# First LayerNorm of a graph-attention and expert kernel folded into its weights and factors, and softmax denominators split once

### What is the reference?

```python
x = x + gnn(layernorm(x), adj)           # x 2048x512, layernorm: (x - m) / sqrt(v + eps), no gain or bias
x = x + ffn(layernorm(x))                # 8 experts, top 2 of them for each row

def gnn(x, adj):                         # 16 heads of 32
    seq = (x @ W_seq).reshape(N, H, DH)
    score1 = einsum('nhd,d->hn', seq, a1); score2 = einsum('nhd,d->hn', seq, a2)
    scores = leaky_relu(score1[:, :, None] + score2[:, None, :], 0.2)
    attn = softmax(scores + (1 - adj) * -65500, axis=-1)
    return elu(einsum('hij,jhd->ihd', attn, seq).reshape(N, 512) @ W_out + b_out)
```

### Which lines change?

x is turned raw, as it lands. W_seqT is loaded first, and ScalarE takes its mean over the input features away in two passes, so that the mean of x drops out of the product; W_seq itself is no longer loaded, but is made by 16 transposes of the centred W_seqT. The reciprocal standard deviation of a row is put on the scores (`by_token`) and on the value factors (`val_B`, `val_D`). The high and low parts of `w12` stand side by side in one stationary operand of 64 columns, and a matmul with `twice` adds the two halves back when the scores are turned. The largest score is taken from columns, over the tokens, after they are scaled. The units of values no longer carry denominators: these are split into three parts once, for all tokens and heads, and the values' rows are laid out as denominator, 32 values, 32 values, denominator. GpSimd keeps one power of the inverse root, VectorE has the Newton step. In the expert layers one ring has three places for two, and a copy of ScalarE stands one pair earlier.

```diff
-OHT_RING = 2
+OHT_RING = 3
...
-            def normalise_first():
-                dve.wait_ge(su_pow, 1)
-                for t in range(QT):
-                    nc.vector.tensor_scalar(xall[:, t, :], xall[:, t, :], mv0[:, t, 0:1], rs0[:, 1, t:t + 1],
-                                            ALU.subtract, ALU.mult).then_inc(xnorm_ok, 1)
...
+            def weight_lows():
+                for k in range(KT):
+                    dve.wait_ge(ws_hi_ok, k + 1)
+                    nc.vector.tensor_tensor(ws_lo[:, k, :], bank[4 + k][:], ws_hi[:, k, :].bitcast(F32),
+                                            ALU.subtract).then_inc(ws_lo_ok, 1)
...
             def columns():
+                cols = bank[0][:].rearrange("p (t s) -> p t s", t=NT)
+                dve.wait_ge(cols_ready, 1)
+                step(nc.vector.tensor_tensor(s2[:], cols[:, :, 0:H], by_token(slice(0, NT), H), ALU.mult))
                 settle()
-                step(nc.vector.reduce_max(gmax[:], gmax4[:], axis=AX.X))
+                SU_MOST[0] = step(nc.vector.tensor_reduce(most_here[:], s2[:].rearrange("p t h -> p h t"), axis=AX.X, op=ALU.max))
+                step(nc.vector.tensor_scalar(s2_neg[:], s2[:], -1.0, None, ALU.mult))
+                dve.wait_ge(most_turned, 1)
+                step(nc.vector.reduce_max(gmax[:], bank[1][0:H, 0:P], axis=AX.X))
...
+            def value_factors():
+                for i, f in enumerate((val_B, val_D)):
+                    dve.wait_ge(exp_ok, i + 1)
+                    nc.vector.tensor_tensor(f[:], den[:, i], by_token(slice(0, NT), H), ALU.mult).then_inc(val_ok, 1)
...
-                for s, f in ((0, col_B), (1, col_D)):
-                    nc.vector.tensor_copy(u[:, :, :, s * Q + DH], f[:, ts, hs])
-                    last = nc.vector.tensor_tensor(u[:, :, :, s * Q:s * Q + DH], sv,
+                for s, f in ((0, val_B), (1, val_D)):
+                    last = nc.vector.tensor_tensor(u[:, :, :, s * DH:(s + 1) * DH], sv,
                                                    f[:, ts, hs].unsqueeze(3).broadcast_to([P, UT, HH, DH]), ALU.mult)
...
+            def den_rests():
+                dve.wait_ge(den_hi_ok, 2)
+                for s in range(2):
+                    dve.wait_ge(val_ok, s + 1)
+                    nc.vector.tensor_tensor(den[:, s], den[:, s], den_hi[:, s], ALU.subtract).then_inc(den_rest_ok, 1)
...
+            SU_TWICE[0] = step(nc.vector.tensor_tensor(twice[:], ident[0:4 * H, 0:2 * H], ident[0:4 * H, 2 * H:4 * H], ALU.add))
             statistics(0)
+            gather_statistics(0, slice(0, 1))
+            score_weights()
+            inverse_root(0, slice(0, 1))
+            lows(0)
+            weight_lows()
             statistics(1)
-            normalise_first()
+            lows(1)
+            own_scores()
             statistics(2)
-            lows(0)
-            score_weights()
+            lows(2)
             statistics(3)
-            lows(1)
-            lows(2)
-            dve.wait_ge(w_in, 16)
-            nc.vector.tensor_copy(ws_hi[:], w_seq[:]).then_inc(ws_hi_ok, 1)
             lows(3)
-            dve.wait_ge(ws_hi_ok, 1)
-            nc.vector.tensor_tensor(ws_lo[:], w_seq[:], ws_hi[:].bitcast(F32), ALU.subtract).then_inc(ws_lo_ok, 1)
-            largest(0)
-            largest(1)
-            largest(2)
-            largest(3)
+            gather_statistics(1, slice(1, NQ))
+            inverse_root(1, slice(1, NQ))
             columns()
+            value_factors()
+            dve.wait_ge(s1_out, 16)
             uv_make(0)
...
+            sp.dma_start(w_seqT[:], W_seqT.rearrange("(g p) n -> p g n", p=P)).then_inc(wT_in, 16)
             sp.dma_start(a_in_col[:], a_cols).then_inc(a_in, 16)
...
+            def centre_weights():
+                act.wait_ge(wT_in, 16)
+                for g in range(NG):
+                    nc.scalar.activation(w_seqT[:, g, :], w_seqT[:, g, :], ACT.Identity,
+                                         accum_out=wT_sum[:, g:g + 1]).then_inc(wT_step, 1)
+                act.wait_ge(wT_step, NG)
+                nc.scalar.activation(wT_less[:], wT_sum[:], ACT.Identity, scale=-1.0 / D).then_inc(wT_step, 1)
+                act.wait_ge(wT_step, NG + 1)
+                for g in range(NG):
+                    nc.scalar.activation(w_seqT[:, g, :], w_seqT[:, g, :], ACT.Identity,
+                                         bias=wT_less[:, g:g + 1]).then_inc(wT_ok, 1)
...
+            act.wait_ge(exp_ok, 4)
+            act.wait_ge(s1_out, 16)
+            for s in range(2):
+                nc.scalar.copy(den_hi[:, s], upper(den[:, s])).then_inc(den_hi_ok, 1)
+            act.wait_ge(den_hi_ok, 2)
+            act.wait_ge(val_ok, 2)
+            for s in range(2):
+                nc.scalar.copy(den_at(s, 0), den_hi[:, s]).then_inc(den_uv_ok, 1)
             for n in range(UPH):
                 uv_hi(n)
                 uv_mid(n)
+                if n == 0:
+                    for s in range(2):
+                        act.wait_ge(den_rest_ok, s + 1)
+                        nc.scalar.copy(den_at(s, 1), upper(den[:, s])).then_inc(den_mid_ok, 1)
...
                 for k in range(KT):
-                    last = three(bank[4 + c % 2][0:2 * H, :], w12_hi[:, k, :], w12_lo[:, k, :],
-                                 xT_hi[:, k, cs], xT_lo[:, k, cs], k == 0, k == KT - 1)
+                    mm(rows[0:4 * H, :], w12[:, k], xT_hi[:, k, cs], start=(k == 0), stop=False, skip_group_check=True)
+                    last = mm(rows[0:2 * H, :], w12[:, k, 0], xT_lo[:, k, cs], start=False, stop=(k == KT - 1),
+                              skip_group_check=True)
...
             pe.wait_ge(const_ok, 1)
...
+            for i in range(16):
+                mm(bank[0][:, 0:P], ident[:], ident[:], start=True, stop=True)
+            turn_x(0)
+            score_columns()
+            turn_weights()
+            turn_x(1)
+            score_rows(0)
+            own_columns()
+            turn_x(2)
+            own_rows_back()
+            score_rows(1)
             project_seq(0)
+            turn_x(3)
+            score_rows(2)
+            score_rows(3)
             pe.wait_ge(rows_kept, NQ)
             for t in range(NT):
-                last = nc.tensor.transpose(bank[0][:, t * 2 * H:(t + 1) * 2 * H], s21T[:, t * P:(t + 1) * P],
-                                           ident[0:2 * H, 0:2 * H])
+                last = to_column(bank[0][:, t * 2 * H:(t + 1) * 2 * H], t)
             last.then_inc(cols_ready, 1)
+            pe.wait_ge(s1T_ok, 1)
+            project_seq(1)
+            pe.wait_ge(su_dve, SU_MOST[0])
+            nc.tensor.transpose(bank[1][0:H, 0:P], most_here[:], ident[:]).then_inc(most_turned, 1)
             pe.wait_ge(su_dve, SU_DIAG[0])
```

More of the change, by code:

```diff
@@ L141, in build @@
         a_blocks = keep("a_blocks", [P, 2, HG], F32, S)
[L142 to L145, removed]
+        wT_sum = keep("wT_sum", [P, NG], F32, S)
+        wT_less = keep("wT_less", [P, NG], F32, S)
+        w12 = keep("w12", [P, KT, 2, 2 * H], F32R, S)
+        s21T = keep("s21T", [2 * 2 * H, N], F32, S)
+        twice = keep("twice", [2 * 2 * H, 2 * H], F32, S)
+        s2 = keep("s2", [P, NT, H], F32, S)
+        s1_own = keep("s1_own", [P, RT, H], F32, S)
+        most_here = keep("most_here", [P, H], F32, S)
         gmax = keep("gmax", [H, 1], F32, S)
@@ L206, in build @@
         S.close()
-        uvr = keep("uvr", [P, 2, UT, HH, Q2], F32)
+        S = ExitStack()
+        s1T = keep("s1T", [H, R], F32, S)
+        S.close()
+        uvr = keep("uvr", [P, 2, UT, HH, 2 * DH], F32)
         S = ExitStack()
@@ L217, in build @@
         mask = keep("mask", [P, RING, BJ, R], F8)
+        S = ExitStack()
+        den = keep("den", [P, 2, NT, H], F32, S)
+        den_hi = keep("den_hi", [P, 2, NT, H], BF16, S)
+        S.close()
         sums = keep("sums", [P, RT, HG, Q2], F32)
@@ L246, in build @@
         blocks_ok = sem("blocks_ok")
+        wT_step = sem("wT_step")
+        wT_ok = sem("wT_ok")
         w12_ready = sem("w12_ready")
-        xnorm_ok = sem("xnorm_ok")
+        ws_raw = sem("ws_raw")
         xT_raw = sem("xT_raw")
@@ L253, in build @@
         ws_lo_ok = sem("ws_lo_ok")
+        own_cols = sem("own_cols")
+        own_turned = sem("own_turned")
+        s1T_ok = sem("s1T_ok")
+        most_turned = sem("most_turned")
         rows_ready = sem("rows_ready")
@@ L258, in build @@
         exp_ok = sem("exp_ok")
+        val_ok = sem("val_ok")
         seq_ready = sem("seq_ready")
         seq_used = sem("seq_used")
+        den_rest_ok = sem("den_rest_ok")
+        den_hi_ok = sem("den_hi_ok")
+        den_uv_ok = sem("den_uv_ok")
+        den_mid_ok = sem("den_mid_ok")
+        den_low_ok = sem("den_low_ok")
         hi_ready = sem("hi_ready")
@@ L327, in build @@
         back_ready = sem("back_ready")
[L329 to L331 removed]
+        C_ALL = 6
+        C_POOL = 5
         XN_ALL = 2 * RT + 4
```

(159 more changed lines are left out.)

64 lines of the change are left out of this document (30 added, 34 removed).

### What did one profiled run look like?

One profiled execution on the slowest core, in us unless ns is written; L12 is line 12 of the kernel. 1 busy time (PEld: TensorE's weight loads), 2 busy tenths in 40 slices (PEclk: granted clock), 3 DMA queues, 4 the chain that ended last, 5 costly groups with the idle time before them and its releaser, 6 DMA issues.

```text
span 392.4 us, 5845 instructions; the slowest of 8 cores (386.0 to 392.4 us)
## 1 busy us (share of the span) xinstructions
PE 334.9 (85%) x2031; PEld 269.5 (69%) x2031; DVE 323.0 (82%) x586; ACT 255.1 (65%) x460; POOL 166.1 (42%) x143
## 2 busy tenths in 40 slices
PE   0299999919999658999967899699999899999994
PEld 0296699918989446776624678588878688777772
DVE  1777779999999999999987797758769997877753
ACT  1149446667776589889258367838678777878740
POOL 1525013540000000203320978639778688777840
PEclk9999999977999989999899999989999999999999
DMA  6952800000100002670182479974999889999901
GB/s 165 305 175 15 82 3 2 0 0 15 19 10 28 1 15 81 200 216 3 12 310 81 153 238 310 303 284 149 295 318 288 309 282 322 310 308 315 317 3 60
DMA packets 18644, 61.81 MB, mean 158 GB/s; under 512 B 4257, under 2 KB 6321, under 8 KB 18610
## 3 DMA queue, kind: packets, MB, share of 16 engines
q1 hardware_dynamic: 16498, 60.86, 48.3%
q0 software_dynamic: 2112, 0.52, 2.3%
HBM read 62.41 MB, written 0.54 MB: 160 GB/s over the span
## 4 chain that ended last, share of the span: by engine, by line
DVE 39%; DMA 21%; PE 14%; POOL 10%; issue 9%; ACT 5%; SPq 0%; DVEq 0%; ACTq 0%; POOLq 0%
DMA w_raw<-ffn_w 19%; POOL dn_lo L994 10%; DVE mask L534 7%; DVE mask L539 6%; DVE uvf L509 5%; DVE uvr L519 3%; DVE uvf L508 3%; DMA xall<-x 3%; PE bank L1459 3%; DVE uv L526 3%; PE bank L1201 3%; PE bank L1203 2%; PE bank L1202 2%; DVE up_lo L597 2%; ACT dn_hi L1055 2%
## 5 line engine op out<-in xcount | busy, mean ns | idle before, releaser
L994 POOL TENSOR_TENSOR dn_lo<-w_raw,dn_hi 128x512 fp32r<-128x512 f32 x64 | 123.7, 1941 | 58.4 <-ACT dn_hi L1055 44.8
L597 DVE TENSOR_TENSOR up_lo<-w_raw,up_hi 128x1024 fp32r<-128x1024 f32 x62 | 89.8, 1458 | 26.3 <-ACT up_hi L1054 25.7
L1054 ACT CAST up_hi<-w_raw 128x1024 fp32r<-128x1024 f32 x64 | 67.4, 1053 | 35.7 <-DMA w_raw<-ffn_w 34.5
L1251 PE MATMUL bank<-uv,mask 128*128 128x198 bf16 x512 | 56.1, 257 | 19.5 <-DVE mask L539 10.8
L1038 ACT ACTIVATE mask<-s_bc,s_big 128x256 fp8e5<-128x256 f32 x160 | 67.2, 496 | 3.5 <-PE bank L1251 1.9
L1251 PEld LDWEIGHTS bank<-uv,mask 128*128 128x128 fp8e5 x512 | 46.4, 100 | 32.4 <-DVE sums L546 11.2
L1201 PE MATMUL bank<-up_hi,Xe_hi 128*128 128x512 f32 x128 | 52.1, 407 | 4.4 <-DVE up_lo L597 2.7
L1203 PE MATMUL bank<-up_hi,Xe_lo 128*128 128x512 f32 x128 | 50.8, 397 | 0.0
L1202 PE MATMUL bank<-up_lo,Xe_hi 128*128 128x512 f32 x128 | 50.7, 396 | 0.0
L1055 ACT CAST dn_hi<-w_raw 128x512 fp32r<-128x512 f32 x64 | 39.6, 618 | 0.0
L974 POOL TENSOR_TENSOR av<-av,sums 128x264 f32<-128x264 f32 x2 | 1.5, 738 | 86.3 <-DVE sums L546 86.3
(11 more groups left out here) (187 smaller groups left out, 676.0 us busy)
## 6 DMA issues: line engine op xcount, KB each, us to landing
w_raw<-ffn_w SPq DMA_DIRECT2D x64, 768.0 KB, 6.4
xall<-x SPq DMA_DIRECT2D x3, 1024.0 KB, 16.4
s_bc<-s_rows SPq DMA_DIRECT2D x16, 128.0 KB, 3.2
xall<-x SPq DMA_DIRECT2D x2, 512.0 KB, 8.1
w_seqT<-W_seqT SPq DMA_DIRECT2D x1, 1024.0 KB, 13.4
w_seq<-W_seq SPq DMA_DIRECT2D x1, 1024.0 KB, 16.9
w_out<-W_out SPq DMA_DIRECT2D x1, 1024.0 KB
adj<-adjT POOLq DMA_DIRECT2D x4, 128.0 KB, 7.1
```

What stands on the lines that cost most here:

```text
L597: nc.vector.tensor_tensor(ul, raw_at(u)[:, 0:WUP], uh.bitcast(F32), ALU.subtract).then_inc(up_lo_ok, 1)
L994: nc.gpsimd.tensor_tensor(dl, raw_at(u)[:, WUP:], dh.bitcast(F32), ALU.subtract).then_inc(dn_lo_ok, 1)
L1054: nc.scalar.copy(uh, raw_at(u)[:, 0:WUP]).then_inc(up_hi_ok, 1)
L1251: last = mm(bank[h % 2][:, t * PARTS * Q2:(t + 1) * PARTS * Q2], mask[:, n % RING, k, t * P:(t + 1) * P], uv[:, j, h, :], start=(j == 0 an ...
```

### What were the times without the change?

| | us |
|---|---|
| time, median of 3 (lowest to highest) | 395.46 (393.34 to 398.04) |
| the profiled execution: time, span of its slowest core | 394.1, 392.4 |
| busy PE, VectorE, ScalarE, GpSimd over the span | 334.9, 323.0, 255.1, 166.1 |
| 52.5 to 85.0: busy PE, VectorE, ScalarE, GpSimd | 26.69, 31.62, 20.66, 13.63 |
| 85.0 to 136.0: the same | 45.15, 49.90, 35.92, 1.99 |
| 205.0 to 392.4: the same | 169.77, 143.49, 124.75, 124.64 |
| first turned x on PE, score weights on PE, their end | 17.11, 20.55, 27.38 |

### What happened to the run time?

Run time went down by 1.1%.

The changed kernel takes 391.12 us (median, 390.13 to 392.05) where the kernel before takes 395.13 in the same runs: a ratio of 0.9894, 95% interval 0.9855 to 0.9933. It is faster by 1.1%, 4.0 us, where about 11 us were forecast (384.5 from 395.46).

A forecast was written before the change was run, and what follows sets the result against it. It took the start's score chain and VectorE, almost always busy making eight value units, as what matters. Units minus 10, start plus 1, later units minus 2 sum to minus 11 us: 384.5 us, range 377 to 392.

The forecast's parts named there:

- The units fall from 32.1 to about 22 us: First value row to first mask: eight units of factored values without copies, paced by ScalarE, shorten the stretch, minus 10 us.
- 2.45 us a unit: VectorE's need per unit of values once the copies of factors go: 2 x 0.6 + 1.25 us.
- priced them on ScalarE only, at 2.4 us: Value units: the new splits of the denominators, a 2.4 us term in the sum of 23.6 us paced by ScalarE.
- The start is even, plus 1 us: Last xT_lo rows to first value row: work leaving VectorE and ScalarE roughly offsets work added there, plus 1 us.
- the projection that stands ahead of the turned maximum: Start: the largest score must be turned behind a projection of about 2.9 us, counted within the plus 1 us.
- the score rows need fewer matmuls: Start: score rows fall from twelve matmuls to eight, counted within the plus 1 us.
- The clock at the very start: Start, slower case: last xT_lo 8 us later, PE's clock falls in the gap; about 400 us, chance 0.05 for slower.
- The mask loop loses two short copies in each later unit, minus 2 us: Mask loop: the eight later units lose two short copies each while VectorE is full, minus 2 us.
- The expert layers are unchanged: Expert layers, after the last x2 row: taken as unchanged, with no gain or loss in the sum.

### Why was the prediction right and wrong?

**Main cause.** The forecast put the whole gain into the LayerNorm and the denominators. In time they brought nothing that can be measured: on the mean of the cores the units take 1.9 us less and the mask loop 2.3 us less, and a start that is 4.6 us longer eats it. With only the expert part of the change undone the kernel takes 394.98 us against 394.43 before, a ratio of 0.9994 (0.9959 to 1.0029). The 4.0 us go with that expert part, which the forecast took as unchanged: a third place in the ring of buffers for the turned selections of rows, and ScalarE's earlier copy into it. TensorE's gather of rows waited 3.0 to 4.0 us for that copy on the eight cores before and does not wait for it now. Put into the kernel before by itself, the part gives 393.08 us against 394.28, a ratio of 0.9951 (0.9902 to 1.0000). So it is worth 3.9 us by undoing it and 1.2 to 1.9 by itself, and its size is not settled more closely. The measured 391.12 us lie inside the range of 377 to 392 by luck: the change is 4.0 us where about 11 were forecast, and it came from another place.

**The units fall from 32.1 to about 22 us: wrong.** They take 30.2. The forecast saw that a copy of 16 elements took 1.47 us because it ended with GpSimd's 1.95 us operation, and concluded that without the copy VectorE would need 2.45 us a unit. The step failed there: the wait belonged to the meeting with GpSimd, not to the copy. The next operation in that place with both operands in SBUF, a subtraction, waits as well: 1.82 us in place of 1.22, so that GpSimd's 1.9 and the subtraction's 1.2 follow each other and a unit takes 3.06 us. With GpSimd taken out of six of the eight units (low parts of their values left out, which a usable kernel would have to make elsewhere) the stretch falls to 26.0 us, units without it come 2.46 us apart, and the time falls to 386.82 us. The Trainium skill states this rule, on the page "SBUF — State Buffer", section "SBUF: two separate sides": a VectorE operation with two SBUF inputs and a GpSimd operation that reads SBUF take the shared port pair in turn, each for the whole instruction. The trace agrees: 1.82 us beside GpSimd, 1.22 without it, and the multiplications that read PSUM keep 0.68 us beside it.

The larger part of the miss in that stretch is the denominators. On the slowest core three units take 2.46 us each, five 3.05, the denominators 5.7 between them and the work on the adjacency 1.8, together 30.2. So the meeting with GpSimd costs 3.0 us in the units themselves. The denominators, split once, cost VectorE 2.45 and 3.77 us, of which the run without GpSimd leaves 0.75 and 2.52; the forecast priced them on ScalarE only, at 2.4 us that stood on no row, and ScalarE took 5.8 us for them (0.72, 2.55 and 2.50).

**The start is even, plus 1 us: wrong.** The first value row comes 4.6 us later on the mean of the cores (50.3 to 54.9) and 6.2 us later on the slowest (53.10 to 59.29). The last xT_lo rows, the low parts of the turned x, end no later than before: at 43.2 us against 43.0 on the slowest cores, at 39.2 against 40.2 on the mean. The loss lies behind them: from there to the first value row every core needed 10.1 us before, and needs 14.6 to 16.2 now. The forecast named the projection that stands ahead of the turned maximum, and set it off against what leaves the engines as if it were hidden. It is not: VectorE is idle for 4.07 us there on the slowest core, as the projection takes 5.2 us at a granted clock of about 0.5 in place of about 2.9 at 1.00 (on this core the clock falls during the 32 short matmuls that turn the scores). With the maximum turned first the value rows start 3.0 us earlier on the mean.

The forecast also counted that the score rows need fewer matmuls, and put nothing down for turning them, which now adds two halves as well. TensorE's timeline on the slowest core before, and then after:

```profile
48.83 1.17 PE L1470 MATMUL bank<-ident,s21T 32*128 32x32 f32 x16
```

```profile
45.99 4.56 PE L1571 MATMUL bank<-twice,s21T 64*128 64x32 f32 x32 [0.67 <-ACT s21T L1083]
```

The turning takes 3.8 to 5.6 us on the eight cores, where it took 1.17, and VectorE waits for it (3.46 us on the slowest core). No run took this away by itself, so its share of the loss is not shown.

The clock at the very start, which the forecast had only as a risk, costs time as well. On four cores x lands late, TensorE is idle for 3.3 to 4.5 us after its first matmuls, and the score weights take 6.83 us at a granted clock of 0.50 in place of 3.6 to 4.0. Before the change three of eight cores had these 6.83 us, too (with a clock row of 1.00 there, so that the cause is not shown for them). As the last xT_lo rows end no later than before, this is no loss against the kernel before, but time that can be won: with TensorE kept busy until x lands seven cores have 3.6 to 4.2 us, and the value rows start 2.0 us earlier on the mean. Neither edit to the start is told apart from the changed kernel in time by itself (389.58 and 389.71 us). With both together the first value row is back at 50.2 us and the kernel takes 387.18 us.

**The mask loop loses two short copies in each later unit, minus 2 us: right.** The loop takes 104.7 us after 107.0.

**The expert layers are unchanged: wrong.** From the last x2 row to the end 186.6 us became 182.0. The diff had two edits for it, and the trace before had the wait of 4.0 us, on its slowest core, that they remove; the forecast put the term at nothing without a look at that wait. With the two edits undone 185.3 us are measured there, and 184.5 with these edits alone in the kernel before, so 1.3 to 2.5 of the 4.6 us are not traced to them.

### What carries over to other kernels?

An operation that is slow because it ends with another engine's operation is a sign of something the two share: before counting its time as saved, ask which operation comes next and whether it needs the same thing. A short piece of work that everything after it waits for, such as a maximum, goes ahead of bulk work on the same engine, all the more where the clock has just fallen. And a diff's smallest lines are priced like its largest: look at the waits of each stretch that they touch.

### What did the runs show of the hardware?

ScalarE's copies of the denominators into their places, 256 elements of two bytes each far apart, took about 1.27 us each (2.55 for two), where the same number written side by side took 0.36 (0.72 for two). Timeline of ScalarE on the slowest core of the changed kernel:

```profile
58.99 0.72 ACT L1234 COPY den_hi<-den 128x256 bf16<-128x256 bf16 x2
59.73 2.55 ACT L1238 COPY uv<-den_hi 128x256 bf16<-128x256 bf16 x2
```

TensorE's granted clock fell during work, too. The slowest core of the changed kernel in stretches (busy time of each engine, then the granted clock), first the turning of the scores, then the projection:

```profile
48.00:50.00 2.00, 2.00 (x15) 2.00 (x14) 0.00 (x0) 0.00 (x0) 0.00 (x0) 0.68 0.00 0
50.00:52.00 2.00, 2.00 (x10) 1.94 (x10) 1.23 (x3) 0.00 (x0) 0.00 (x0) 0.50 0.00 0
52.00:54.00 2.00, 2.00 (x11) 2.00 (x11) 0.00 (x0) 0.00 (x0) 0.00 (x0) 0.50 0.00 0
```

TensorE shows as busy for the whole of these 6 us, and yet the clock falls from 1.00 in the 2 us before them to 0.68, and then to 0.50, the level of 1.2 GHz, from 50 to 54 us.
